# First batches taken in pieces, and their place in the load queue, in eight stages of a hybrid network kernel

**Trace summary.** One profiled execution on the slowest core, in us unless ns is written; L12 is line 12 of the kernel. 1 busy time (PEld: TensorE's weight loads), 2 busy tenths in 40 slices (PEclk: granted clock), 3 DMA queues, 4 the chain that ended last, 5 costly groups with the idle time before them and its releaser, 6 DMA issues. The chain is left out here.

```text
span 14772.9 us, 150709 instructions
## 1 busy us (share of the span) xinstructions
PE 10947.0 (74%) x35368; PEld 5487.2 (37%) x35368; DVE 12177.3 (82%) x11196; ACT 6885.5 (47%) x8815; POOL 10832.3 (73%) x5784
## 2 busy tenths in 40 slices
PE   6637777777777777777677777777777777777967
PEld 3322222222222222225433333333333333457736
DVE  2339999999999999955699999999999999633367
ACT  6544444444444444444444544444444444422445
POOL 0019999999999999900599999999999999500600
PEclk7769999999999999967889999999999999875967
DMA  3337777877777777744466666666666666445341
GB/s 104 107 102 190 191 196 191 199 192 191 195 191 197 190 198 191 184 141 110 143 189 186 188 186 188 187 188 187 188 188 187 186 187 189 160 101 169 91 115 62
DMA packets 1052471, 2483.20 MB, mean 168 GB/s; under 512 B 290545, under 2 KB 389113, under 8 KB 1033793
## 3 DMA queue, kind: packets, MB, share of 16 engines
q1 hardware_dynamic: 1051585, 2473.51, 61.2%
HBM read 2234.26 MB, written 238.73 MB: 167 GB/s over the span
## 5 line engine op out<-in xcount | busy, mean ns | idle before, releaser
L791 POOL TENSOR_TENSOR l1s_p<-l1s_h,l1s_c 128x704 f32<-128x704 f32 x2304 | 3857.7, 1725 | 118.6 <-PE l1s_psY L630 111.9
L791 POOL TENSOR_TENSOR l0s_p<-l0s_h,l0s_c 128x1024 f32<-128x1024 f32 x1536 | 3582.0, 2354 | 66.7 <-PE l0s_psY L630 61.3
L630 PE MATMUL l1s_psY<-l1s_p,l1s_ident 128*128 128x512 f32 (+1 forms) x9216 | 3439.1, 508 | 121.0 <-DVE l1s_yacc L855 89.4
L630 PE MATMUL l0s_psY<-l0s_p,l0s_ident 128*128 128x512 f32 x6144 | 3194.6, 654 | 121.5 <-DVE l0s_yacc L855 110.0
L722 ACT ACTIVATE l1s_a<-l1s_dt,l1s_A 128x704 f32<-128x704 f32 x2304 | 1955.2, 849 | 2533.3 <-DVE l1s_h L844 2527.2
L722 ACT ACTIVATE l0s_a<-l0s_dt,l0s_A 128x1024 f32<-128x1024 f32 x1536 | 1713.3, 1116 | 2530.5 <-DVE l0s_h L844 2515.0
L630 PEld LDWEIGHTS l1s_psY<-l1s_p,l1s_ident 128*128 128x128 f32 x9216 | 1726.8, 207 | 1715.3 <-issue 1391.6
L844 DVE TENSOR_TENSOR_SCAN l0s_h<-l0s_a,l0s_h,l0s_b 128x1024 f32<-128x1024 f32 x936 | 2170.0, 2337 | 0.0
L844 DVE TENSOR_TENSOR_SCAN l1s_h<-l1s_a,l1s_h,l1s_b 128x704 f32<-128x704 f32 x1248 | 2061.2, 1670 | 0.0
L630 PEld LDWEIGHTS l0s_psY<-l0s_p,l0s_ident 128*128 128x128 f32 x6144 | 1260.7, 209 | 1548.2 <-issue 1254.2
L829 DVE TENSOR_TENSOR l1s_b<-l1s_du,l1s_psB 128x704 f32<-128x704 f32 x1872 | 1620.7, 866 | 197.1 <-PE l1s_psB L620 124.5
(11 more groups left out here) (311 smaller groups left out, 14765.4 us busy)
## 6 DMA issues: line engine op xcount, KB each, us to landing
l1s_c<-bc SPq DMA_DIRECT2D x2304, 352.0 KB, 3.8
l0s_c<-bc SPq DMA_DIRECT2D x3072, 256.0 KB, 4.3
l1s_brow<-bc SPq DMA_DIRECT2D x432, 352.0 KB, 4.9
l0s_brow<-bc SPq DMA_DIRECT2D x576, 256.0 KB, 5.3
signs<-l0a_sg SPq DMA_DIRECT2D x32, 768.0 KB, 9.7
l0b_S<-signs SPq DMA_DIRECT2D x16, 1536.0 KB, 11.6
a<-l2b_A SPq DMA_DIRECT2D x16, 1536.0 KB, 5.6
l2c_A<-a SPq DMA_DIRECT2D x32, 768.0 KB, 9.2
```

What stands on the lines that cost most here:

```text
L630: mm = nc.tensor.matmul(psY[:, x:y], ident[:], p[:, n % PB, x:y], start=(n == 0), stop=(n == N - 1))
L791: nc.gpsimd.tensor_tensor(p[:, n % PB, :], h[:, n, :], c_[:, i % CB, :], ALU.mult).then_inc(p_made, 1)
```

**Starting point.**

| what | us |
| --- | --- |
| median of 3 runs (range) | 14786.2 (14781.43 to 14793.38) |
| profiled execution: span | 14772.9 |
| PE busy / DVE busy / POOL busy in the span | 10947.0 / 12177.3 / 10832.3 |
| two scans: longest idle of their ScalarE ahead of the scan step, l1s and l0s | 2527.2 and 2515.0 |
| first wait of PE for a load in l1a (X), l1b (F) | 16.1, 26.4 |
| first wait of PE for a load in l1d (table), l1e (G) | 22.6, 23.0 |
| first wait of PE for a load in l2d (D) | 27.0 |
| first matmul of l1d, l1e, l2b, l2c, at | 12779.19, 13129.66, 13424.94, 13619.99 |
| matmuls of l2b, run without a wait | 164.17 |

**Task.**

```python
# L0: four scan directions, projections of signs of xs
x_dbl = bilinear(xs, Wl, sl, bl)              # rows_branch (tag l0b)
# L1: gated state space block on the spectrum
xf = rfft2(x, norm='ortho')                   # dft_rows (l1a), gated_branch (l1b)
xc, z = split(x1 @ in_proj_w.T); xc = silu(conv3x3(xc)); y = selective_scan(xc)
y = layernorm(y) * silu(z); att = y @ out_proj_w.T        # gated_end (l1d)
x = x + irfft2(att, norm='ortho')             # gated_end (l1d), idft_cols (l1e)
# L2: global filter over 4096 tokens
h = bn(layernorm(x) @ w1.T)                   # fft_in (l2a, not touched)
X = fft(h, axis=tokens)                       # fft_first (l2b), fft_middle (l2c)
X = relu(X * diag(r, i) + (rb, ib)); d = ifft(X) @ w2.T   # fft_middle (l2c), fft_last (l2d)
x = x + bn(d)                                 # fft_last (l2d)
```

**Change tried.** In l0b, l1a, l1e, l2b and l2d the load of batch 0 is cut into four pieces, in l1d into two, each with its own semaphore, and the engines wait for a piece where they first use it. In l2b each piece takes with it its quarter of the table; in l2d and l1e each piece of D or G is followed by its piece of x. In l0b and l1d the small table that the first matmuls use goes first, on a semaphore of its own. In l1b the weights are issued after batch 0's load, and in l2c the 4096 KB table goes after batch 0's first load, in four pieces. Each touched stage gets one to eight more semaphores. Bytes and arithmetic stay as they are. The core of the diff:

```diff
 rows_branch (l0b)
-                for dst, src in ((w, w_in), (ident, ident_in), (par, par_in)):
-                    sp.dma_start(dst[:], src).then_inc(weights_loaded, 16)
+                sp.dma_start(ident[:], ident_in).then_inc(ident_loaded, 16)
+
+                def load_first(r):
+                    for b in range(2):
+                        sp.dma_start(S[0][:, b, 8 * r:8 * r + 8], sg_in[b, 0].rearrange("c l -> (c l)").rearrange(
+                            "(p j x) -> p j x", j=T, x=192)[:, 8 * r:8 * r + 8]).then_inc(s_first[r], 16)
...
-                load(0)
+                load_first(0)
+                for dst, src in ((w, w_in), (par, par_in)):
+                    sp.dma_start(dst[:], src).then_inc(weights_loaded, 16)
+                for r in range(1, 4):
+                    load_first(r)
...
+                                if k == 0 and g % 2 == 0:
+                                    pe.wait_ge(s_first[g // 2], START + 32)
 dft_rows (l1a)
+                    if b == 0:
+                        for r in range(4):
+                            l = slice(r * 1536, r * 1536 + 1536)
+                            sp.dma_start(X[:, 0, l], rows[:, l]).then_inc(x_first[r], 16)
 gated_branch (l1b)
-                for dst, src in ((table, table_in), (win, win_in), (cpar, cpar_in), (wx, wx_in)):
-                    sp.dma_start(dst[:], src).then_inc(weights_loaded, 16)
+                sp.dma_start(table[:], table_in).then_inc(table_loaded, 16)
...
                 load(0, 0)
                 load(0, 1)
+                for dst, src in ((win, win_in), (cpar, cpar_in), (wx, wx_in)):
+                    sp.dma_start(dst[:], src).then_inc(weights_loaded, 16)
 gated_end (l1d)
-                sp.dma_start(mean[:], mean_in).then_inc(weights_loaded, 16)
-                for m in range(3):
-                    sp.dma_start(ys[0][:, m], y_in[0, m * 128:(m + 1) * 128, :]).then_inc(y_loaded[0], 16)
+                sp.dma_start(mean[:], mean_in).then_inc(mean_loaded, 16)
+                for r in range(2):
+                    l = slice(r * 3 * W, r * 3 * W + 3 * W)
+                    for m in range(3):
+                        sp.dma_start(ys[0][:, m, l], y_in[0, m * 128:(m + 1) * 128, l]).then_inc(y_first[r], 16)
...
-                pe.wait_ge(weights_loaded, START + 64)
+                pe.wait_ge(mean_loaded, START + 16)
 idft_cols (l1e)
-                load(0)
+                for r in range(4):
+                    h = slice(16 * r, 16 * r + 16)
+                    for dst, src in parts_in(0, G[0]):
+                        sp.dma_start(dst[:, h, :], src[:, h, :]).then_inc(g_first[r], 16)
+                    sp.dma_start(x[0][:, r * 1536:r * 1536 + 1536], x_in(0)[:, h, :]).then_inc(x_first[r], 16)
 fft_first (l2b)
-                sp.dma_start(table[:], table_in).then_inc(table_loaded, 16)
...
-                load(0)
+                for r in range(4):
+                    l = slice(16 * r, 16 * r + 16)
+                    sp.dma_start(table[:, l], table_in[:, l]).then_inc(first[r], 16)
+                    sp.dma_start(h[0][:, l], h_in[0].rearrange("(p n) c -> p n c", p=64)[:, l]).then_inc(first[r], 16)
...
                     for i in range(32):
+                        if b == 0 and i % 8 == 0:
+                            pe.wait_ge(first[i // 8], START + 32)
 fft_middle (l2c)
-                for dst, src in ((m, m_in), (coef, coef_in), (table, table_in), (w2, w2_in)):
+                for dst, src in ((m, m_in), (coef, coef_in), (w2, w2_in)):
                     sp.dma_start(dst[:], src).then_inc(weights_loaded, 16)
...
                 load(0)
-                load(1)
+                for r in range(4):
+                    l = slice(16 * r, 16 * r + 16)
+                    sp.dma_start(table[:, l], table_in[:, l]).then_inc(table_loaded[r], 16)
+                    if r == 0:
+                        load(1)
 fft_last (l2d)
-                load(0)
+                for q in range(4):
+                    n, l = slice(16 * q, 16 * q + 16), slice(1536 * q, 1536 * q + 1536)
+                    for r in range(2):
+                        sp.dma_start(D[0][r * 64:r * 64 + 64, l].rearrange("k (n c) -> k n c", c=96),
+                                     d_in[0, r * 64:r * 64 + 64, :].rearrange("n (k c) -> k n c", c=96)[:, n]).then_inc(d_first[q], 16)
+                    sp.dma_start(x[0][:, l], x_in[0].rearrange("(p n) c -> p (n c)", p=64)[:, l]).then_inc(x_first[q], 16)
```

More of the change, by code:

```diff
@@ L906, in rows_branch @@
         s_loaded = [sem(f"s_loaded{i}") for i in range(2)]
+        ident_loaded, s_first = sem("ident_loaded"), [sem(f"s_first{r}") for r in range(4)]
         weights_loaded, turned0, turned1, copied0, copied1 = map(
@@ L949, in _ @@
             def _(pe):
-                pe.wait_ge(weights_loaded, START + 48)
+                pe.wait_ge(ident_loaded, START + 16)
                 with pe.Fori(0, 2) as q:
@@ L953, in _ @@
                         it = q * 4 + k
-                        pe.wait_ge(s_loaded[k % 2], START + (q * 2 + k // 2 + 1) * 32)
+                        pe.wait_ge(s_loaded[k % 2], START + (q * 2 + k // 2 + k % 2) * 32)
                         for g in range(G + 1):
                             if g < G:
+                                if k == 0 and g % 2 == 0:
+                                    pe.wait_ge(s_first[g // 2], START + 32)
                                 for b in range(2):
@@ L965, in _ @@
                                 n = g - 1
+                                if k == 0 and g == 1:
+                                    pe.wait_ge(weights_loaded, START + 32)
                                 pe.wait_ge(copied[0], START + it * G + n + 1)
@@ L976, in _ @@
             def _(act):
-                act.wait_ge(weights_loaded, START + 48)
+                act.wait_ge(weights_loaded, START + 32)
                 def part(it, m, v):
@@ L1315, in dft_rows @@
         loaded, stored = [t.sem(f"loaded{i}") for i in range(2)], [t.sem(f"stored{i}") for i in range(2)]
+        x_first = [t.sem(f"x_first{r}") for r in range(4)]
         mm_done = t.sem("mm_done")
@@ L1330, in _ @@
                         sp.wait_ge(mm_done, START + 12 * (b - 1))
-                    sp.dma_start(X[:, b % 2], x_in[b].rearrange("(h w) c -> h (w c)", h=64)).then_inc(loaded[b % 2], 16)
+                    rows = x_in[b].rearrange("(h w) c -> h (w c)", h=64)
+                    if b == 0:
+                        for r in range(4):
+                            l = slice(r * 1536, r * 1536 + 1536)
+                            sp.dma_start(X[:, 0, l], rows[:, l]).then_inc(x_first[r], 16)
+                    else:
+                        sp.dma_start(X[:, b % 2], rows).then_inc(loaded[b % 2], 16)
                     if b:
@@ L1341, in _ @@
                 for b in range(4):
-                    pe.wait_ge(loaded[b % 2], START + b // 2 * 16 + 16)
+                    if b:
+                        pe.wait_ge(loaded[b % 2], START + (b + 1) // 2 * 16)
                     for c in range(12):
+                        if b == 0 and c % 3 == 0:
+                            pe.wait_ge(x_first[c // 3], START + 16)
                         i = b * 12 + c
@@ L1394, in gated_branch @@
         sem = t.sem
+        table_loaded = sem("table_loaded")
         weights_loaded, cols_mm, x1_made, proj_mm, pad_made, z_made = map(
@@ L1467, in _ @@
             def _(pe):
-                pe.wait_ge(weights_loaded, START + 64)
+                pe.wait_ge(table_loaded, START + 16)
                 def project(b):
@@ L1480, in project @@
                     pe.wait_ge(x1_made, START + b * 16 + 16)
+                    pe.wait_ge(weights_loaded, START + 48)
                     for i in range(6 * NP):
@@ L1584, in _ @@
                 nc.vector.memset(pad[:], 0.0).then_inc(cleared, 1)
-                dve.wait_ge(weights_loaded, START + 64)
+                dve.wait_ge(weights_loaded, START + 48)
                 def convolve(b, m):
@@ L1649, in gated_end @@
         y_loaded = [sem(f"y_loaded{i}") for i in range(2)]
+        mean_loaded, y_first = sem("mean_loaded"), [sem(f"y_first{r}") for r in range(2)]
         z_loaded = [sem(f"z_loaded{i}") for i in range(2)]
@@ L1680, in _ @@
             def _(pe):
-                pe.wait_ge(weights_loaded, START + 64)
+                pe.wait_ge(mean_loaded, START + 16)
                 def average(b, c):
                     i = b * CH + c
-                    if c == 0:
-                        pe.wait_ge(y_loaded[b % 2], START + b // 2 * 48 + 48)
+                    if b == 0:
+                        if c % 3 == 0:
+                            pe.wait_ge(y_first[c // 3], START + 48)
+                    elif c == 0:
+                        pe.wait_ge(y_loaded[b % 2], START + (b + 1) // 2 * 48)
                     pe.wait_ge(centred, START + max(i - 1, 0) * 3)
@@ L1728, in _ @@
             def _(act):
-                act.wait_ge(weights_loaded, START + 64)
```

(38 more changed lines are left out.)

**Estimate beforehand.** The prediction took each stage's start to be bound by its first load, and l1e and l2d by transfers throughout. Stage gains of 59 us minus 5 for presets and issues left 54: 14732 us, 8 chances in 10 between 14706 and 14761.

**Effect.** Change in run time: -0.31%.

The changed kernel took 14736.02 us (median of 7 runs, 14727.75 to 14751.94), the kernel before 14784.82 us in the same session (7 runs, 14778.6 to 14793.38): 48.8 us less. The ratio is 0.9969, with a 95% interval of 0.9959 to 0.998, so between 0.2% and 0.4% faster.

What follows compares the result with a forecast made beforehand.

Steps and rivals of the forecast that it cites:

- Its frame: Start of each touched stage: engines idle until the first load completes; gains reach the end unless later transfers bind the stage.
- The largest single term: l2b's start: the first quarter of table and batch takes 6.4 us instead of about 25.6, 19 us gained, all kept.
- l2c, 13 us forecast: l2c's start: the 4.19 MB table leaves the first matmul's way, 14 us at 296 GB/s, counted as 13.
- In l0b the forecast took 300 GB/s: l0b's start: three quarters of 3.1 MB at about 300 GB/s give 8 us, the weights 1.
- the guess of 4: l1a's start: an estimated gain of 4 us.
- l1b was forecast at 4: l1b's start: 0.95 MB of weights leave the front, 4 us gained.
- The transfer-bound stages: l1e and l2d: an earlier batch only queues its successor's load earlier behind the same bytes; 1 and 5 us gained.
- The small gap: l2d: a small gap closes, within the 5 us counted for this stage.
- l1d, 4 us forecast: l1d's start: half of y without output weights, 6 us earlier at 419 GB/s; the gate then waits for z, so 4.
- The presets and issues: All touched stages: some thirty more semaphores to preset and two dozen more issues take back an estimated 5 us.
- The rival: Small interleaved pieces move slower in transfer-bound stages, presets and issues cost several us per stage: 14820 us; chance of slower 0.02.

**Why the prediction was right or wrong.**

The forecast was 54 us less, 14732 us; 48.8 us less, 14736.02 us, were measured. Its frame held: engines stand still at a stage's start until the first load is complete, the stages don't overlap, so what a stage keeps reaches the end. Several of its terms were off, most of them too high.

**The main cause** is the earlier start of the Fourier filter's first two stages. With the change in l2b and l2c alone the kernel took 14754.88 us against 14783.81 us: 28.9 us less (12 to 40 by its interval), where the whole change gave 48.8. The traces, which vary less, show 19.3 us in l2b and 9.5 us in l2c. The largest single term is l2b: its first matmul waited 16.1 us instead of 35.5 and its 512 recorded matmuls then ran on without a gap that shows, so the stage got 19.3 us shorter, where 19 were forecast. With two pieces instead of four the wait grew by 6.25 us; the 1.31 MB of one more quarter make 6.4 us at 205 GB/s, the rate of the whole load over 10 us before the change.

**l2c, 13 us forecast, 9.4 measured in one pair of traces and 9.5 by the means over all traces, was mis-sized.** The step was to take the 4.19 MB table out of the wait at 296 GB/s, 14 us. That rate came from a stretch of 10 us in which the fast transfer of the table ended and the slow load of A began. Over the four 3 us stretches of the table and the small tables beside it the rate was 409 GB/s, which makes 10.2 us for 4.19 MB. In l0b the forecast took 300 GB/s, and its wait got 7.0 us shorter instead of 9: stretches of 3 us in its load showed 385 to 440 GB/s. The stage as a whole got 6.7 us shorter in that pair of traces and 8.4 by the means. In l1a the guess of 4 was too small: 5.6 measured. Three quarters of its 1.57 MB, a load to 64 partitions, make 5.8 us at the 205 GB/s of l2b. l1b was forecast at 4 and gave 4.1.

**The transfer-bound stages, l1e and l2d, were right in mechanism** and too high in size. Forecast were 1 and 5 us; measured were 0.1 and 3.4 in the one pair of traces, -1.5 and 2.6 by the means. Their first matmuls came 9.9 and 11.3 us sooner, and batch 0 of l1e was done 8.7 us sooner, but the x of batch 1 landed no sooner and VectorE waited 14.7 us for it instead of 5.3. When the loads of batches 1 to 3 were left out, the same pieces shortened l1e by 9.1 us and l2d by 16.1 us. So it is the later loads that take the gain, and not the pieces, their waits or their issues. The small gap that the forecast saw closing in l2d is in the trace: before, the x of batch 1 landed 50.2 us after the stage's first issue and the load of batch 2 was issued only then, at 50.9; after, it was issued at 38.3 us, and the last x landed at 101.4 us instead of 105.5.

**l1d, 4 us forecast, kept 1.4 of the 5.2 us that its first matmul gained.** The forecast had the first matmul 6 us sooner at 419 GB/s; the bytes that leave its way, 2.0 MB, make 4.7 us at that rate. It named the loss, the gate (the product with z) waiting for z, but charged 2 us for it. The z that the gate needs landed no sooner than before, 20.0 us after the stage's first issue against 19.6, so the gate came only 2.4 us sooner. Another 1.4 us went, in this pair of traces, at the start of batch 3, where TensorE's granted clock was still 0.50 when 24 matmuls ran that had found it at 1.00 before: they took 5.22 us instead of 4.17.

**The presets and issues**, thirty more semaphores and two dozen more issues, were forecast to cost 5 us on top. There were 36 and 39. From the last store of l2c to the first issue of l2d it took 6.77 us before and 7.32 us with eight more semaphores, 0.07 us each. Thirty-six new ones make an estimated 2.5 us, and they are already inside the stage gains above. So the total came nearer than its terms, by luck: the stage terms added up to 59 us in the forecast and to 50.0 in the traces, and the charge of 5 us covered more than half of that excess of 9.

The rival, a kernel slower than before at 14820 us, needed small interleaved pieces to move at a lower rate in the transfer-bound stages. They lost about 1 us in 44 at most. In l1e the loads of the first two batches, 6.4 MB, took 44.0, 42.9 and 43.0 us from the stage's first issue in the three traces with whole loads, and 44.1, 44.5 and 43.6 us with pieces. In l2d it was 50.2, 50.0 and 49.9 us against 48.2, 49.4 and 49.3. In l2b, too, pieces of 0.5 and 0.8 MB moved at 199 to 222 GB/s and whole loads at 187 to 223. The Trainium skill, "DMA: Bandwidth & Descriptors", section "Rules for kernel authors", asks for 128 partitions and at least 1 MiB per transfer for full bandwidth. The traces agree on the partitions, with 409 GB/s to 128 and 205 GB/s to 64, while pieces below 1 MiB cost nothing that shows with the queue kept full. In l1e a small loss may be there: the mean of its length was 116.9 us with whole loads (118.3, 116.0, 116.5) and 118.4 us with pieces (118.2, 119.3, 117.8), and 0.8 us of it shows as a later issue of batch 1. It is too small to settle.

**What to carry to other kernels.**

Cutting a stage's first load pays what the first piece is smaller by, divided by the rate of that very load, and only if the stage is not limited by transfers behind it: check the next batch's load before counting the first one's. Take the rate from stretches short enough to hold one transfer only. Where the queue is full from the start, the pieces move the wait from batch 0 to batch 1; there an earlier start gives nothing, while fewer bytes do: with three quarters of the loads left out l1e took 109.2 us instead of 118.3.

**What the runs showed of the hardware.**

Loads to 64 partitions moved at half the rate of loads to 128: 205 GB/s in l2b (over 10 us) and 212 to 222 GB/s for A of l2c, against 409 GB/s for the tables of l2c and 393 to 427 GB/s for y and z in l1d (stretches of 4 us), with the DMA engines recorded as busy nearly all the time in both (shares of 0.90 to 1.16). The loads of l1e, in packets of under 512 bytes, moved at only 148 GB/s on average over 35 us before the change (127 to 184 in stretches of 5 us) at shares of 0.75 to 1.36, so the share tells that the engines are occupied, not how much they move. The Trainium skill, "SBUF — State Buffer", section "Door 1: The DMA port swizzle (why `[64,N]` ≈ `[32,N]`)", says that partitions 0 to 63 reach only half of the ports through which transfers write; the trace agrees, with half the rate. A of l2c goes to the two halves in turn, 64 partitions per transfer on one queue, and stayed at 212 to 222 GB/s, so a gain from using both halves doesn't show. Its runs are also shorter, 768 bytes, and which of the two binds was not separated.

TensorE's granted clock did not rise with the earlier start. It was 0.50, the 1.2 GHz level, while TensorE waited for the first load of l2b and through all of its 512 recorded matmuls, in both kernels, although the engine stood busy without a gap (before, then after):

```profile
13425.00:13590.00 165.00, 164.12 (x512) 163.61 (x512) 35.69 (x64) 30.66 (x64) 0.00 (x0) 0.50 0.60 196
13401.00:13565.00 164.00, 163.92 (x512) 163.41 (x512) 35.16 (x64) 30.66 (x64) 0.00 (x0) 0.50 0.73 223
```

The unchanged scan l1s took between 5568 and 5581 us from one execution to the next. A single pair of profiles can hide or feign a difference of 13 us, more than most of the terms here.
